# One row of 4624 bytes per expert: both weight matrices and biases brought by one load per slot

**Trace summary.** One profiled execution on the slowest core, in us unless ns is written; L12 is line 12 of the kernel. 1 busy time (PEld: TensorE's weight loads), 2 busy tenths in 40 slices (PEclk: granted clock), 3 DMA queues, 4 the chain that ended last, 5 costly groups with the idle time before them and its releaser, 6 DMA issues.

```text
span 908.2 us, 18471 instructions
## 1 busy us (share of the span) xinstructions
PE 730.6 (80%) x6293; PEld 415.4 (46%) x6294; DVE 484.2 (53%) x1304; ACT 660.9 (73%) x679; POOL 306.0 (34%) x353
## 2 busy tenths in 40 slices
PE   0378446677789898989898989898989989897766
PEld 0267112233255555546464646464646454553222
DVE  2763686485364636374646464645555555544252
ACT  0112037767679798989898988888897989799893
POOL 9000007767524242324232323233333323232231
PEclk9999999898799999999999999999999999999797
DMA  8733539567476767667676858585858494918082
GB/s 220 246 128 116 135 102 253 190 199 202 143 175 183 186 184 179 187 185 192 176 205 171 210 148 219 140 227 143 225 144 231 129 252 118 240 44 194 17 248 73
DMA packets 107584, 157.98 MB, mean 174 GB/s; under 512 B 13406, under 2 KB 74744, under 8 KB 104952
## 3 DMA queue, kind: packets, MB, share of 16 engines
q1 hardware_dynamic: 99464, 140.87, 58.5%
q0 software_dynamic: 4352, 8.95, 2.9%
q10 hardware_dynamic: 3664, 6.87, 2.2%
HBM read 106.85 MB, written 48.75 MB: 171 GB/s over the span
## 4 chain that ended last, share of the span: by engine, by line
PE 46%; DVE 14%; ACT 10%; issue 2%; POOL 1%; DMA 0%; ACTq 0%; POOLq 0%; DVEq 0%
PE pv L703 14%; PE raw L653 8%; ACT S L869 7%; DVE oT L991 4%; PE pv L728 4%; PE misc L790 4%; ACT raw L860 3%; PE pv L783 3%; DVE hid L979 3%; PE misc L783 2%; PE misc L733 2%; PE raw L642 2%; DVE rest L918 2%; PE misc L768 2%; DVE partsA L927 1%
## 5 line engine op out<-in xcount | busy, mean ns | idle before, releaser
L869 ACT ACTIVATE S<-raw,par 128x1024 f32<-128x1024 f32 x320 | 356.0, 1113 | 120.5 <-PE raw L653 117.7
L860 ACT ACTIVATE raw<-raw 128x1024 f32<-128x1024 f32 x320 | 326.2, 1020 | 33.3 <-PE raw L642 33.3
L653 PE MATMUL raw<-QS,LK 63*128 63x512 bf16 (+3 forms) x1024 | 199.5, 306 | 38.8 <-ACT S L869 37.0
L642 PE MATMUL raw<-QS,RK 64*128 64x512 bf16 (+3 forms) x1024 | 200.0, 307 | 13.3 <-DMA RK<-k_parts 13.3
L703 PE MATMUL pv<-S,V 128*32 128x512 f32 (+3 forms) x2048 | 180.2, 473 | 20.5 <-DVE hid L979 8.7
L1160 POOL TENSOR_SCALAR_AFFINE_SELECT S<-S 128x512 f32<-128x512 f32 x64 | 40.7, 636 | 352.0 <-ACT S L869 351.9
L653 PEld LDWEIGHTS raw<-QS,LK 63*128 63x128 f16 x1024 | 72.4, 95 | 163.3 <-ACT S L869 99.5
L991 DVE COPY oT<-pv 128x512 f32<-128x512 f32 x64 | 44.3, 692 | 147.3 <-PE pv L703 147.3
L703 PEld LDWEIGHTS pv<-S,V 128*32 128x32 f32 x2048 | 54.0, 114 | 81.2 <-issue 65.3
L1185 POOL DMA_INDIRECT y_by_token<-ysb,idt x72 | 69.5, 965 | 64.3 <-DVE ysb L986 47.4
L642 PEld LDWEIGHTS raw<-QS,RK 64*128 64x128 bf16 x1024 | 74.3, 96 | 21.8 <-DMA RK<-k_parts 14.2
(11 more groups left out here) (199 smaller groups left out, 894.8 us busy)
## 6 DMA issues: line engine op xcount, KB each, us to landing
w<-w_transposed_b SPq DMA_DIRECT2D x72, 320.0 KB, 5.0
w<-w_transposed_b SPq DMA_DIRECT2D x72, 258.0 KB, 3.0
QS<-q_parts SPq DMA_DIRECT2D x48, 256.0 KB, 8.4
RK<-k_parts SPq DMA_DIRECT2D x48, 256.0 KB, 4.3
QS<-a_parts SPq DMA_DIRECT2D x16, 480.0 KB, 5.6
QS<-ah_parts SPq DMA_DIRECT2D x16, 480.0 KB, 8.1
q_parts<-partsQ SPq DMA_DIRECT2D x16, 384.0 KB, 3.7
k_parts<-partsK SPq DMA_DIRECT2D x16, 384.0 KB
```

The costliest lines, as they stand in the source:

```text
L642: m = mm(raw[n % NBUF][:, col:col + T - qs], RK[b % 2][:, h, kt * P:(kt + 1) * P], QS[b % 2][0:RK_ROWS, h, qs:T], start=col // T not in ba ...
L653: yield mm(raw[n % NBUF][:, col:col + T - qs], LK[b % 2][LIN0:ROWS, kt * P:(kt + 1) * P], QS[b % 2][LIN0:ROWS, h, qs:T], start=False, stop ...
L860: nc.scalar.activation(x, x, ACT.Tanh).then_inc(t_done, 1)
L869: nc.scalar.activation(S[:, Q % 2, c, :], raw[n % NBUF][:], ACT.Exp, scale=par[:, 0:1]).then_inc(e_done, 1)
```

**Starting point.**

- median of 3 runs: 910.23 us
- lowest, highest: 908.55, 911.05 us
- the profiled execution's own time: 910.08 us
- its span in the trace: 908.2 us
- busy: TensorE matmul: 730.6 us (80%)
- busy: ScalarE: 660.9 us (73%)
- busy: VectorE: 484.2 us (53%)
- busy: GpSimd: 306.0 us (34%)
- moved by DMA: 107584 packets, 157.98 MB, mean 174 GB/s

**Task.**

```python
# 16 x 512 tokens, D = 128; attention: 16 heads of 8
xn = _layernorm(x)
logits = xf @ Wr.T + br                      # xf: 8192 x 128
expert_idx = jnp.argmax(logits, axis=-1)     # one of 8 experts
h = relu(einsum('td,efd->etf', xf, W1) + b1[:, None, :])   # d_ff = 512
y = einsum('etf,edf->etd', h, W2) + b2[:, None, :]
out = y[expert_idx, arange(tokens)]
x = x + attention(xn) + out
```

**Change tried.** Both matrices of an expert and both biases lie in one row of an HBM tensor and in one tile per slot; `w1` and `w2` become views of them. One load per slot replaces two. It waits for the slot's `h` and `y` job, and stands where the loads of `w2` stood in the queue; the job `h` waits for it.

```diff
-        w1_d = nc.dram_tensor("w1_transposed_b1", [E, P, F + FC], F32, kind="Internal").ap()
-        w2_d = nc.dram_tensor("w2_transposed_b2", [E, P, F + D], F32, kind="Internal").ap()
+        w_d = nc.dram_tensor("w1_b1_w2_b2_transposed", [E, P, W1_ROW + W2_ROW], F32, kind="Internal").ap()
+        w1_d, w2_d = w_d[:, :, 0:W1_ROW], w_d[:, :, W1_ROW:W1_ROW + W2_ROW]
...
-        w1 = [sb(f"w1_{i}", [P, F + FC]) for i in range(FG)]
-        w2 = [sb(f"w2_{i}", [P, F + D]) for i in range(FG)]
+        w12 = [sb(f"w12_{i}", [P, W1_ROW + W2_ROW]) for i in range(FG)]
+        w1, w2 = [x[:, 0:W1_ROW] for x in w12], [x[:, W1_ROW:W1_ROW + W2_ROW] for x in w12]
...
-                    pe.wait_ge(w1_in[i], k * 16 + 16)
+                    pe.wait_ge(w_in[i], k * 16 + 16)
...
-                    pe.wait_ge(w2_in[i], k * 16 + 16)
...
-            def load_w1(k, i):
+            def load_w(k, i):
                 if k > 0:
                     wait_used(k - 1, f"h{i}")
-                e = expert(k * FG + i)
-                sp.dma_start(w1[i][:], w1_d[bass.ds(e, 1)].rearrange("e p f -> p (e f)")).then_inc(w1_in[i], 16)
-
-            def load_w2(k, i):
-                if k > 0:
                     wait_used(k - 1, f"y{i}")
                 e = expert(k * FG + i)
-                sp.dma_start(w2[i][:], w2_d[bass.ds(e, 1)].rearrange("e p f -> p (e f)")).then_inc(w2_in[i], 16)
+                sp.dma_start(w12[i][:], w_d[bass.ds(e, 1)].rearrange("e p f -> p (e f)")).then_inc(w_in[i], 16)
...
                     store_a(bn)
-                    load_w1(k + 1, 0)
                     store_q(bn)
                     load_a(bn)
-                    load_w1(k + 1, 1)
                     load_q(bn)
                     bank, n = TURN[b, "v"]
                     sp.wait_ge(full[bank], n + 1)
                     load_x(b + 2)
-                    load_w1(k + 1, 2)
                     for i in range(FG):
-                        load_w2(k + 1, i)
+                        load_w(k + 1, i)
                     if ahead:
                         load_rows(k + 2)
-                        for i in range(FG):
-                            load_w1(k + 2, i)
-                        load_w2(k + 2, 0)
+                        load_w(k + 2, 0)
                     with general(sp):
                         shift(bn)
                     if ahead:
-                        load_w2(k + 2, 1)
-                        load_w2(k + 2, 2)
+                        load_w(k + 2, 1)
+                        load_w(k + 2, 2)
```

More of the change, by code:

```diff
@@ L46 @@
 DX = D + 1
+W1_ROW, W2_ROW = F + FC, F + D
 SAFE_RANGE = 40.0
@@ L543, in layer @@
     xt_d, qp_d, kp_d, ap_d, ah_d, hp_d = (g[k] for k in ("xt_d", "qp_d", "kp_d", "ap_d", "ah_d", "hp_d"))
-    w1_d, w2_d, xs_d, y_d, mx_d = (g[k] for k in ("w1_d", "w2_d", "xs_d", "y_d", "mx_d"))
+    w_d, w1_d, w2_d, xs_d, y_d, mx_d = (g[k] for k in ("w_d", "w1_d", "w2_d", "xs_d", "y_d", "mx_d"))
     etile, posu, mean, rstd = (g[k] for k in ("etile", "posu", "mean", "rstd"))
@@ L597, in layer @@
         fx_in, id_chain, id_ok = sem("fx_in"), sem("id_chain"), sem("id_ok")
-        w1_in, w2_in = ([sem(f"{n}{i}") for i in range(FG)] for n in ("w1_in", "w2_in"))
+        w_in = [sem(f"w_in{i}") for i in range(FG)]
         y_sent, y_in, sum_ok, final_out = [sem(f"y_sent{i}") for i in range(FG)], [sem(f"y_in{i}") for i in range(FG)], sem("sum_ok"), sem("final_out")
@@ L1374, in _ @@
                         for i in range(FG):
-                            load_w1(0, i)
-                        for i in range(FG):
-                            load_w2(0, i)
+                            load_w(0, i)
                         sp.wait_ge(xs_done, 1)
```

**Estimate beforehand.** The prediction took a lockstep of TensorE and ScalarE to bound the expert elements, over 47 us each. Its terms summed to zero, plus now and then a late row: 911 us, range 907 to 920 us.

**After the run.** The edit hardly moved the run time (+0.32%).

The changed kernel takes 913.3 us (median of 20 runs, 910.1 to 916.57) against 910.76 us of the kernel before (20 runs). The ratio is 1.0032 with a 95% interval of 1.002 to 1.0044: slower, by 1.8 to 4.0 us.

A forecast was written before the change was run, and what follows sets the result against it.

The forecast's parts named there:

- Fewer loads give nothing by themselves: In the twelve expert elements, TensorE and ScalarE in lockstep set the time, with no weight-tile wait; fewer loads gain nothing.
- The change acts through when weights land: First-projection weights, formerly fetched after a slot's hidden step, now wait for its output step; second group's lead is short.
- The lead is about 7.5 us each: Second group: first row issued about 411 us, third about 413.5 us, needed by hidden steps at 418.45 and 420.98 us.
- The three land near 416.3, 418.1 and 420 us, 1 to 2 us before their steps: Second group's rows, under 1.9 us each at 310 GB/s or better, counted back from 420 us, land before their hidden steps.
- the queue's last landing would stay where it was: Second group's loads: same bytes, two 258 KB loads leaving the queue ahead, so it runs dry near the same 420 us.
- The strongest way to slower: Second group's first row takes 5.0 + 3.0 us, lands 0.8 us late; TensorE loses 10 us over twelve elements: 920 us.
- Zero, plus now and then a late row: 911 us: Whole kernel: rows land in time, first group safe with some 15 us, so no change except an occasional late row.

**Why the prediction was right in its range and wrong in its margin.**

**Terms.** An expert element is one of twelve passes of the loop of about 47 us each. It carries two groups, A and B, of three slots; a slot's hidden step uses the expert's first matrix, its output step the second. Both groups use the same three buffers. "After the projection" counts from the matmuls of the attention's output projection, which mark each element.

**The main cause.** The change is slower by 0.32% (interval 0.20 to 0.44%) because the merged row of the second group's third slot lands a little after TensorE wants it. The last load of that group lands at about the same time in both kernels, in the median 14.2 us after the projection before the change and 14.1 us with it. Before, it brought only the third slot's second matrix, used at 23.5 us. Now it also brings that slot's first matrix, which the hidden step wants at 13.92 us and which before was in by 9.7 to 12.6 us. In the profiled execution this hidden step started late in nine of the twelve elements, by 0.15 to 1.19 us. With the two loads back for the second group alone the kernel took 909.86 us (909.82 us before). With two loads issued as late as the merged row, the three first matrices ahead of the three second ones, it took 909.07 us. With the expert's number read ahead of the wait, so that the rows left 0.4 to 0.8 us earlier, it took 909.71 us.

**"Fewer loads give nothing by themselves": right.** Packets fell from 107584 to 97212 and the time did not fall. The kernel with merged loads issued earlier has a ratio of 1.0003 (0.9988 to 1.0018).

**"The change acts through when weights land", at the second group: right.** The first group's merged loads stayed in the kernel that has the old time back.

**"The lead is about 7.5 us each": wrong.** It took the end of TensorE's output step as the moment of issue. But the buffer is free when VectorE has read the step's result, and SyncE then reads the expert's number and issues, which took 1.0 us for the first row and 1.14 us for the second; the third stands behind the second and followed it by 1.2 us. Counted in the times of the trace before, the three rows leave at 412.1, 413.7 and 414.95 us, not at 411 to 413.5. The lead of the third was 13.92 - 7.89 = 6.0 us and its flight 6.25 us; over the twelve elements the lead was 6.0 to 6.4 us and the flight 6.0 to 7.5 us.

**"The three land near 416.3, 418.1 and 420 us, 1 to 2 us before their steps": wrong, and this is the step that failed.** That the queue's last landing would stay where it was is borne out (14.2 and 14.1 us after the projection). But the forecast took the place where the DMA share falls, 420 us, for that landing. The share counts packets where they begin. The last weight load of the kernel before was issued at 415.26 us, took 5.8 us and landed at 421.1 us, already behind the 420.98 us of the third hidden step; it did no harm there, because the output step that used it came at 430.60 us. Put on the old scale, the three rows of the element shown landed at 416.2, 419.6 and 421.2 us. The first came as forecast, the other two 1.5 and 1.2 us later, and the margin of 1 us for the third was -0.2. (592 KB at 310 GB/s are 1.91 us, a little over the 1.9 said, which changes nothing.)

**The strongest way to slower (920 us) was half right.** A late row was the mechanism, but it was placed at the first slot, by adding the landing times 3.0 + 5.0 us. Two landing times do not add: 258 KB had a median of 3.0 us and 320 KB of 5.0, and the 578 KB of both have 4.9 us. The first row was on time in every element. Over all 72 merged rows the trace after has, from issue to landing:

```profile
DMA to landing us min/median/max: 3.3/4.9/7.5
```

The Trainium skill, page "DMA: Bandwidth & Descriptors", section "Anatomy of one DMA — SWDGE (gpsimd) path", fits one transfer from GpSimd's path as about 2.0 us plus the bytes at 436 GB/s, with the fixed part paid mostly for the last write's confirmation. For 592 KB that is an estimate of 3.4 us. These loads are SyncE's; the shortest of them, 3.3 us, agrees with it, and the median of the three issued at 509 to 512 us, 5.9 us, does not, as there a row stands behind others.

**The sum.** "Zero, plus now and then a late row: 911 us" named what happened and gave it too little: in the profiled execution the expert elements took 5.6 us longer, 5.0 us of it by the late start of the third hidden step, and between the medians of the two kernels lie 2.5 us (2.9 us by the ratio). Nothing in the sum said how late a row would come, so that the loss stayed small is luck: with the same three rows asked for in the order third, second, first slot, so that the first slot's row came 3.9 us or more after it was wanted, the kernel took 996.59 us (one run). The chance of a slowdown over 0.3% stood at 0.35, with no change preferred; the interval of 0.20 to 0.44% has this line inside it. What remains open is how much of this is due to each row from one execution to the next: only one execution of each kernel has a trace.

**What to carry to other kernels.**

Merging two loads into one joins their conditions: the row leaves when its last reader is done and counts as landed when its last byte is in, and both moved against TensorE here. So ask first which load lands last and who wants its bytes: the last landing hardly moved here (14.2 and 14.1 us after the projection), but what it brought was wanted 9.6 us sooner. The lead of a load is counted from the engine that frees the buffer, through the register reads of the issuing queue, to the first use, and is set against the landing time in that crowded place, not against bytes over a rate. Where the margin was under a microsecond, reading the expert's number ahead of the wait (ratio 1.0003 to the kernel before instead of 1.0032) or bringing first what is used first (909.07 us against 909.82 us before) was enough here.

**What the runs showed of the hardware that was not expected.**

A wait of TensorE can cost more than its length. With the rows of the second group asked for in reverse, the mean wait was 4.5 us per element, and an element took 52.6 to 54.9 us instead of 47.01: in one of them, after 4.6 us without a matmul, the granted clock was 0.51, the 1.2 GHz level, for the next 4.7 us, and eight matmuls took 2.04 us instead of 1.06. After the waits of 0.5 and 1.0 us in the changed kernel the granted clock stayed at 1.00. The Trainium skill, page "TensorE: Matmul & The Clock Gate", section "Part 1: The HAM clock gate (the "warmup" mystery)", has an idle TensorE at 1.2 GHz and a busy one at 2.4 GHz; the trace agrees, with 0.51 after the idleness and 1.00 ahead of it.

A row fetched by an expert's number costs SyncE about 1.2 us from one issue to the next (511.09 to 512.30 us) although its DMA instruction takes 0.35 us; the read of the expert's number and the address work fill the rest. They lie in the lead unless they are moved ahead of the wait, which let the first row of a group leave 0.8 us earlier.
